# A four-layer graph network on one core: serial chains rebuilt, one product on ScalarE, node tables in three fp32r passes

**Profiler page.** One profiled execution on the slowest core, in us unless ns is written; L12 is line 12 of the kernel. 1 busy time (PEld: TensorE's weight loads), 2 busy tenths in 40 slices (PEclk: granted clock), 3 DMA queues, 4 the chain that ended last, 5 costly groups with the idle time before them and its releaser, 6 DMA issues.

```text
span 982.3 us, 13626 instructions
## 1 busy us (share of the span) xinstructions
PE 911.7 (93%) x5052; PEld 716.4 (73%) x5052; DVE 674.0 (69%) x1469; ACT 445.9 (45%) x793; POOL 191.0 (19%) x141
## 2 busy tenths in 40 slices
PE   4898997999977999999995799999999999999995
PEld 3666886888865887778664388888888888888852
DVE  8799975788786999999995555555454444554424
ACT  6435324555544677777662143333333333334311
POOL 1000003444461367766640000000000000000000
PEclk9989998999997999999999799999999999999998
DMA  8113222000002333633330200000000000030000
GB/s 281 44 66 133 94 85 97 17 17 9 10 22 93 117 120 114 212 120 122 93 106 13 73 22 12 11 12 11 11 12 11 11 11 12 12 139 1 1 1 21
DMA packets 27994, 58.11 MB, mean 59 GB/s; under 512 B 4404, under 2 KB 5012, under 8 KB 26776
## 3 DMA queue, kind: packets, MB, share of 16 engines
q1 hardware_dynamic: 27928, 57.24, 17.5%
HBM read 39.91 MB, written 17.32 MB: 58 GB/s over the span
## 4 chain that ended last, share of the span: by engine, by line
PE 81%; DVE 15%; ACT 2%; issue 1%; DMA 0%; DVEq 0%; SPq 0%; ACTq 0%
PE PS L786 15%; PE PS L787 15%; PE PS L1133 12%; PE PS L1150 6%; PE PS L1149 6%; PE PS L1148 6%; DVE MSG L1625 2%; PE PS L943 2%; PE PS L780 2%; PE PS L1136 1%; PE PS L1135 1%; PE PS L950 1%; PE PS L874 1%; PE PS L876 1%; PE PS L877 1%; PE PS L875 1%
## 5 line engine op out<-in xcount | busy, mean ns | idle before, releaser
L786 PE MATMUL PS<-MSG,EN 128*128 128x512 f32 x512 | 205.3, 401 | 8.4 <-DVE MSG L1625 7.4
L787 PE MATMUL PS<-MSG,EN 128*128 128x512 f32 x512 | 200.7, 392 | 0.0
L786 PEld LDWEIGHTS PS<-MSG,EN 128*128 128x128 f32 x512 | 96.6, 189 | 43.0 <-DVE MSG L1625 20.0
L1723 DVE TENSOR_TENSOR HT<-U,HT 128x512 fp32r<-128x512 f32 x64 | 44.3, 692 | 99.3 <-ACT U L744 99.3
L741 ACT ACTIVATE MSG<-U 128x512 fp32r<-128x512 f32 x64 | 40.5, 632 | 157.2 <-DVE U L1728 157.2
L787 PEld LDWEIGHTS PS<-MSG,EN 128*128 128x128 f32 x512 | 96.8, 189 | 19.1 <-issue 0.2
L1723 DVE TENSOR_TENSOR MSG<-U,MSG 128x512 fp32r<-128x512 f32 x64 | 44.3, 692 | 82.5 <-ACT U L744 82.5
L1148 PE MATMUL PS<-W2S,HT 128*128 128x512 f32 x256 | 99.6, 389 | 0.0
L1149 PE MATMUL PS<-W2S,HT 128*128 128x512 f32 x256 | 99.6, 389 | 0.0
L1150 PE MATMUL PS<-W2S,HT 128*128 128x512 f32 x256 | 99.6, 389 | 0.0
L477 POOL TENSOR_SCALAR ST<-src_row,node_col 128x512 fp32r<-128x512 uint8 x32 | 51.8, 1631 | 214.9 <-PE PS L950 150.0
(11 more groups left out here) (305 smaller groups left out, 1820.0 us busy)
## 6 DMA issues: line engine op xcount, KB each, us to landing
WN<-l_filter_w SPq DMA_DIRECT2D x64, 256.0 KB, 2.7
l_filter_w<-WN SPq DMA_DIRECT2D x32, 256.0 KB, 2.0
l_filter_w<-HT SPq DMA_DIRECT2D x32, 256.0 KB, 2.0
L<-in_ea64T SPq DMA_DIRECT2D x32, 128.0 KB, 2.8
EA<-in_ea20T SPq DMA_DIRECT2D x16, 192.0 KB, 2.6
LW<-in_L_W1ab SPq DMA_DIRECT2D x1, 2048.0 KB, 8.0
WN<-in_L_W SPq DMA_DIRECT2D x2, 1024.0 KB, 5.0
LW<-in_L_W SPq DMA_DIRECT2D x1, 2048.0 KB, 9.4
```

The source lines that it names most:

```text
L786: pe.matmul(o, lhsT, hi, start=start, stop=False, skip_group_check=skip)
L787: return pe.matmul(o, lhsT, lo, start=False, stop=stop, skip_group_check=skip)
L1723: tt(lo, l3_scratch(kind, n, j), f(hi), ALU.subtract).then_inc(sem(f"l3{kind}_lo"), 1)
```

**Timings so far.**

| what | value |
|---|---|
| time, median of 3 runs | 978.22 us (977.05 to 983.07) |
| the profiled execution's own time | 984.13 us |
| its span | 982.3 us |
| TensorE busy | 911.7 us (93%) |
| VectorE busy | 674.0 us (69%) |
| ScalarE busy | 445.9 us (45%) |
| GpSimd busy | 191.0 us (19%) |
| chain that ended last, by engine | PE 81%, DVE 15%, ACT 2% |
| mean granted TensorE clock | 0.969 |

**Computes.**

```python
h = jnp.maximum(_layernorm(x, axis=-1), 0.0)     # ahead of each layer
...
# third layer (F = 128), per edge: sj, vj = gathered rows, Yv = unit vector, W = filter of the edge
o0a = sj * Y0
o0b = jnp.einsum('efi,ei->ef', vj, Yv) / np.sqrt(3.0)
...
agg = jax.ops.segment_sum(x_ij, idx_i, num_segments=n)
S = agg[:, :2 * F] @ (W1_s / np.sqrt(2 * F))
V = jnp.einsum('nmi,mc->nci', agg[:, 2 * F:8 * F].reshape(n, 2 * F, 3), W1_v) / np.sqrt(2 * F)
S = shifted_softplus(S)
S = S @ (W2_s / np.sqrt(C))
V = jnp.einsum('nci,cd->ndi', V, W2_v) / np.sqrt(C)
...
# fourth layer
edge_feat = jnp.concatenate([x[src], x[dst], edge_attr], axis=-1)
h = mish(edge_feat @ W1 + b1)
messages = mish(h @ W2 + b2)
agg = jax.ops.segment_sum(messages, dst, num_segments=x.shape[0])
u = mish(jnp.concatenate([x, agg], axis=-1) @ W3 + b3)
out = u @ W4 + b4
y = x + out
return (y - mu) * jax.lax.rsqrt(var + LN_EPS) * gamma + beta
```

**Change tried.** It touches every serial stretch between the loops, the message of the third loop, and the computation of the fourth layer's node tables. The layer norms rectify ahead of the multiplication with the inverse deviation, and give out their halves singly; Newton's step has three instructions for four. The third layer's weights are scaled by GpSimd at the start, X is added to that layer's output on TensorE by a multiplication with the identity, and the norm reads the sum from PSUM. The diff, cut:

```diff
# names
+        l2_first = u(2304, 2, F)
+        W1_hi = flat(HT)[:, 4 * C:12 * C].rearrange("p (k c) -> p k c", k=8)
+        W1_lo = flat(HID).rearrange("p (k c) -> p k c", k=8)
+        h3_hi, h3_lo = (flat(MSG)[:, k * KC * N:(k + 1) * KC * N].rearrange("p (k n) -> p k n", k=KC) for k in range(2))
+        turned_bank = (4, 7, 0, 1)
+        V_bank = (3, 4, 7)
# sync
-            sp.wait_ge(sem("x_done"), layers)
-            sp.dma_start(out, X[:]).then_inc(sem("out"), 16)
-            sp.wait_ge(sem("out"), 16)
+            for h in range(NH):
+                sp.wait_ge(sem("x_done"), 4 + h)
+                sp.dma_start(out[:, h], X[:, h]).then_inc(sem("out"), 16)
+            sp.wait_ge(sem("out"), 16 * NH)
# gpsimd
+            for w, scale in ((W1sv[:, 0, 0], c * Y0), (W1sv[:, 0, 1], c / float(np.sqrt(3.0))), (W1sv[:, 1, 0], c),
+                             (W1sv[:, 1, 1], c * Y0), (W2sv[:], 1.0 / float(np.sqrt(F)))):
+                pool.tensor_scalar(w, w, scale, None, ALU.mult).then_inc(sem("l2_scaled"), 1)
...
+                def table_weights_low(k):
+                    pool.wait_ge(sem("l3_w1_hi"), k + 1)
+                    pool.tensor_tensor(W1_lo[:, k], LW[:, k], f(W1_hi[:, k]), ALU.subtract).then_inc(sem("l3_w1_lo"), 1)
                 for g in range(NG):
                     targets(g, g % 2, g >= 2)
                     columns(g, g % 2, g >= 2)
+                    if g in (11, 12, 13, 14):
+                        table_weights_low(2 * (g - 11))
+                        table_weights_low(2 * (g - 11) + 1)
# scalar, third loop
+                def table_weights_high(k):
+                    act.wait_ge(sem("in_L3_W1ab"), 16)
+                    act.activation(W1_hi[:, k], LW[:, k], ACT.Copy).then_inc(sem("l3_w1_hi"), 1)
+                def first_product(t):
+                    act.wait_ge(sem("l2_g_ps"), t + 1)
+                    act.activation(l2_first[:, t % 2], l2_bank(t)[:, F:2 * F], ACT.Copy,
+                                   scale=Yv[:, bass.ds(t, 1), 0]).then_inc(sem("l2_first"), 1)
...
                         outer(t, j % 2, not (start and j < 2))
+                        if t + 1 < T:
+                            first_product(t + 1)
                         high(t, j % 2, not (start and j < 2))
                         if loop_tile(t - 1) is not None:
                             filter_evict(loop_tile(t - 1))
+                        if t % 2 and 37 <= t < 53:
+                            table_weights_high((t - 37) // 2)
# tensor, behind the third loop
+                for h in range(NH):
+                    for k in range(4):
+                        src = X[:, h, 0:F] if k == 0 else X[:, h, F + k - 1:C:3]
+                        pe.matmul(bank(5 + h)[:, k * F:(k + 1) * F], ident[:], src, start=k == 0, stop=False,
+                                  skip_group_check=True)
                 scatter(T - 1, NG - 1, 1, G - 1, False, True)
...
-                node_mm(5, h3T, LW).then_inc(sem("l3_tab_ps"), 1)
-                node_mm(1, h3T, LW, w0=KC).then_inc(sem("l3_tab_ps"), 1)
+                def table(k0, w0):
+                    for h in range(NH):
+                        for k in range(KC):
+                            n = h3_hi[:, k, h * P:(h + 1) * P]
+                            pe.matmul(bank(k0 + h), n, W1_hi[:, w0 + k], start=k == 0, stop=False)
+                            pe.matmul(bank(k0 + h), n, W1_lo[:, w0 + k], start=False, stop=False)
+                    pe.wait_ge(sem("l3_h_lo"), 2)
+                    for h in range(NH):
+                        for k in range(KC):
+                            m = pe.matmul(bank(k0 + h), h3_lo[:, k, h * P:(h + 1) * P], W1_hi[:, w0 + k],
+                                          start=False, stop=k == KC - 1)
+                    m.then_inc(sem("l3_tab_ps"), 1)
+                table(1, 0)
+                pe.wait_ge(sem("x_done"), 3)
+                table(5, KC)
...
# tensor, fourth loop
-                body(0, 0)
+                edge_src(0, 0, 0)
+                edge_src(0, 0, 1)
+                pe.wait_ge(sem("l3_ready"), 2)
+                edge_dst(0, 0, 0)
+                edge_dst(0, 0, 1)
+                for m in range(2, G):
+                    edge_src(0, 0, m)
+                    edge_dst(0, 0, m)
# tensor, behind the fourth loop
+                node_in(1, 0, 2)
+                pe.wait_ge(sem("l3_copies"), 1)
+                turn(0, agg3)
+                pe.wait_ge(sem("l3_copies_act"), 1)
+                turn(1, agg3)
+                node_in(1, 2, KC)
+                pe.wait_ge(sem("l3_copies"), 2)
+                node_agg(0, 0, KC)
+                pe.wait_ge(sem("l3_copies_act"), 2)
+                node_agg(1, 0, 2)
+                pe.wait_ge(sem("l3_u"), 1)
+                turn(0, UA[0])
+                node_agg(1, 2, KC)
+                pe.wait_ge(sem("in_L3_W4"), 16)
+                pe.wait_ge(sem("l3_copies"), 3)
+                node_out(0, 0, 2)
+                pe.wait_ge(sem("l3_u"), 2)
+                turn(1, UA[0])
+                node_out(0, 2, KC)
+                pe.wait_ge(sem("l3_copies"), 4)
+                node_out(1, 0, KC)
# vector, norms
             def relu_norm(tag):
-                moments(tag, X)
-                for h in range(NH):
-                    last = ts(Hn[:, h], X[:, h], mv[:, h, 0:1], rs[:, 1, h:h + 1], ALU.subtract, ALU.mult)
-                chain(last)
-                ts(Hn[:], Hn[:], 0.0, None, ALU.max).then_inc(sem("h_ready"), 1)
+                moments(tag, lambda h: X[:, h])
+                for h in range(NH):
+                    last = ts(Hn[:, h], X[:, h], mv[:, h, 0:1], 0.0, ALU.subtract, ALU.max)
+                rsqrt(tag, last)
+                for h in range(NH):
+                    ts(Hn[:, h], Hn[:, h], rs[:, 1, h:h + 1], None, ALU.mult).then_inc(sem("h_ready"), 1)
# vector, second loop
+                        if t == 13:
+                            denominators()
+                        if t == 15:
+                            dve.wait_ge(sem("in_l1_affine"), 32)
+                            chain(with_beta(V[:, 2]))
# vector, third loop
-                    ts(m[:, 1], x[:, 1], y[:, 0:1], None, ALU.mult).then_inc(sem("l2_dot"), 1)
+                    dve.wait_ge(sem("l2_first"), t + 1)
...
-                    stt(m[:, 1], x[:, 2], y[:, 1:2], m[:, 1], ALU.mult, ALU.add).then_inc(sem("l2_dot"), 1)
+                    stt(m[:, 1], x[:, 2], y[:, 1:2], l2_first[:, q], ALU.mult, ALU.add).then_inc(sem("l2_dot"), 1)
# vector, ahead of the fourth loop
+                moments("n3", lambda h: bank(5 + h))
...
+                for q in range(2):
+                    dve.wait_ge(sem("l3_h"), q + 1)
+                    tt(h3_lo[:, 2 * q:2 * q + 2], h3T[:, 2 * q:2 * q + 2], f(h3_hi[:, 2 * q:2 * q + 2]),
+                       ALU.subtract).then_inc(sem("l3_h_lo"), 1)
+                for h in range(NH):
+                    new = bank(5 + h).rearrange("p (a b) -> p a b", a=4)
+                    cp(by_kind(X[:, h], 0), new[:, 0])
+                    last = cp(by_kind(X[:, h], 1), new[:, 1:4])
                 last.then_inc(sem("x_done"), 1)
                 dve.wait_ge(sem("in_L3_W2"), 16)
                 split(W2S[:, 0], W2S[:, 1], WN[:]).then_inc(sem("l3_w2split"), 1)
```

More of the change, by code:

```diff
@@ L760, in _ @@
                 act.preload_act_table_set("natural_log_exp_and_others")
-                norm("n3o")
+                for h in range(NH):
+                    norm_half(f"n3o{h}", h)
         @block.tensor
@@ L766, in transpose_nodes @@
             def transpose_nodes(tag, src, k0):
-                pe.wait_ge(sem("h_ready"), NORMS.index(tag) + 1)
-                for k in range(KC):
-                    for h in range(NH):
+                for h in range(NH):
+                    pe.wait_ge(sem("h_ready"), NORMS.index(tag) * NH + h + 1)
+                    for k in range(KC):
                         o = bank(k0 + k // 2)[:, (k % 2) * N + h * P:(k % 2) * N + h * P + P]
                         m = pe.transpose(o, src[:, h, k * P:(k + 1) * P], ident[:])
-                    if k % 2:
-                        m.then_inc(sem("turned_ps"), 1)
+                        if h and k % 2:
+                            m.then_inc(sem("turned_ps"), 1)
             def node_mm(k0, xT, w, nk=KC, w0=0, start=True, stop=True):
@@ L1063, in scatter @@
                                      start, stop)
+                        if stop and h == 0:
+                            m.then_inc(sem("l2_scat_h0"), 1)
                     m.then_inc(sem("l2_scat"), 1)
@@ L1095, in _ @@
-                pe.wait_ge(sem("l2_aggT_act"), 1)
-                pe.wait_ge(sem("in_l2_weights"), 80)
+                        if h and k % 2:
+                            m.then_inc(sem("l2_aggT_ps"), 1)
+                pe.wait_ge(sem("l2_scaled"), 5)
+                pe.wait_ge(sem("l2_copies_act"), 3)
                 for k in range(2):
```

(168 more changed lines are left out.)

100 lines of the change are left out of this document (54 added, 46 removed).

**Estimate beforehand.** Limits: TensorE in the third loop to about 455 us, then VectorE; from 524.43 to 561.85 us, serial waits. Terms 8 + 6 + 4 + 10 + 6 = 34 us, about 31 kept: 947 us, range 938 to 958.

**Effect.** Run time went down by 2.7%.

| | before | after |
|---|---|---|
| time, median of 4 runs | 980.64 us | 954.78 us (951.95 to 955.32) |
| ratio, with 95% interval | | 0.973 (0.9683 to 0.9778) |
| span of the profiled execution | 982.3 us | 953.5 us |
| mean granted TensorE clock | 0.969 | 0.98 |
| chain that ended last | followed over the whole span | followed back to 451 us only |

In a second series on one chip the two took 977.64 and 955.41 us, a ratio of 0.977 (0.9756 to 0.9785). The kernel is 22 to 26 us faster. The time lies in the stated range and the direction was right; the forecast gain of 31 us was too high.

What follows compares the result with a forecast made beforehand.

Steps and rivals of the forecast that it cites:

- The end: Behind the fourth loop, 949.86 to 979.24 us, serial by halves: interleaving and a norm for each half should save 10 us.
- The third loop, 8 us: One VectorE record per tile to ScalarE: 7 us in the late tiles, 1 or 2 us in the early, TensorE-limited ones.
- The copies and subtractions fit into idle time.: Third loop: ScalarE's eight weight copies and GpSimd's eight subtractions were to fit into those engines' idle time.
- The tables, 4 us: Fourth layer's node tables: three passes take 12 us for 16.42 us; VectorE's preparation then ends last, so 4 us counted.
- Copies, scaling and X on TensorE, 4 us: Between third loop and node tables: VectorE scaling (2.75 us) gone, copies split, X added on TensorE, products by part: 4 us.
- The norm, 2 us: Norm in the serial stretch from 524.43 us to the end of the node tables at 561.85 us: 2 us gained.
- The first layers, 6 us: The first norms, the denominators and beta in the second layer: some 6 us gained.
- The strongest way to the other side: Third loop: ScalarE delays VectorE 0.4 us in each of 64 tiles, GpSimd slows it, eating the rest: about 985 us.

**Why the prediction was right in the sum and wrong in some steps.**

The forecast was 947 us, with a range of 938 to 958 us, and faster; the kernel took 954.78 us, 25.9 us less than before. The main cause of the measured gain is that serial stretches were shortened by interleaving halves and dividing copies: 9.4 us from the last edge products to the end, 6.0 us between the third loop's last scatter and the norm behind it, 4.5 us from the first turn to the fourth loop, 4.1 us ahead of the third loop. For the largest, the end, a run shows it: with the end alone put back the kernel took 963.3 us on a chip where the kernel before took 978.99 us, a gain of 15.7 us; the kernel after took 955.4 us on a chip where the kernel before took 977.64 us, a gain of 22.2 us. For the others it is read from the traces; no run puts one of them back as a whole. To this the first product on ScalarE adds 9.6 us in the third loop, 7.3 us of it from the ninth tile on, and the weights' splitting takes back 4.3 us.

- **The end.** Forecast as 10 us by interleaving the halves and a norm for each; measured as 9.4 us between the traces, 8.7 us in the trace with the end alone put back, and 6.5 to 7.9 us in time. This step held.
- **The third loop, 8 us.** The forecast gave 7 us to the last 20 tiles and 1 or 2 us to the early ones, taken as bound by TensorE because it showed busy for 134.92 of 135.00 us. Both steps failed, and that their sum came near the measured 5.3 us is luck. The early tiles, up to the 44th, gained 5.4 us (4.0 us in a second profile), the last 20 nothing: 65.4 us before, 65.5 us after. In the early tiles TensorE did 387 instructions before and 399 after, in the same 90 us at the same granted clock; four tiles took 13.12 us before, with TensorE's filter products and without them, and 12.69 us after. VectorE's chain had been setting the pace, with some 3% of room on TensorE by these counts. In the last 20 tiles the product is worth 3.9 us when nothing is split: in VectorE's chain its 0.35 us and the next multiplication's 0.33 us became 0.42 us together, and while filter products last four tiles still take 12.69 us. The splitting took these 3.9 us back. With the product back on VectorE, all else kept, the loop from the ninth tile on took 185.8 us in place of 177.3 us, and the kernel 964.2 us.
- **"The copies and subtractions fit into idle time."** That step failed too, the other way. They are idle time of GpSimd, but beside its subtraction with two operands VectorE's subtraction, 1.22 us, takes 2.3 us, four times over. Splitting makes the loop 4.3 us longer, or 4.2 us with the product on VectorE; with a one-operand instruction in GpSimd's place 3.1 us of the 4.3 are gone. The Trainium skill, page "SBUF — State Buffer", section "Who interferes with whom", states that a VectorE instruction with two SBUF inputs contends with a GpSimd instruction that reads SBUF. The trace agrees for the subtraction: where VectorE's (1.22 us alone) meets a pair of GpSimd's (1.3 us alone), GpSimd's first ended at 460.0 us, VectorE's at 461.13, GpSimd's second at 462.28, each nearly its own length after the one before. Beside GpSimd's instructions with one tensor operand, which also read SBUF, it shows less: VectorE's took 1.21 to 1.40 us beside the one-hot comparisons, where GpSimd's own went from 0.92 to as much as 2.00 us, and 1.21 to 1.63 us beside the multiplication by a constant, which it overlapped almost wholly (457.89 to 459.52 us against 457.72 to 459.33). There the measurement decides.
- **The tables, 4 us.** The size was near (4.5 us from the first turn to the fourth loop), and the reason given, that VectorE's preparation ends last there, is what the chain of waits shows from 533 to 546 us; in a second profile of the same kernel the tables ended last, with the fourth loop no earlier (16.6 us after the first turn in place of 16.5). But the three passes themselves are only 2.0 us of that stretch. They were priced at 0.24 us each, from a stretch at a granted clock of 1.00, 12 us in all; here TensorE had been idle for 4.7 us, the granted clock was 0.50 (1.2 GHz) from 529.9 to 536.2 us, passes took 0.43 us each in that time, and all 48 took 13.2 us. As a whole they lose: with fp32 tables and no splitting the kernel took 952.0 us, 3.4 us less than with them, and 4.8 us less when each is set against the kernel before on its own chip. The forecast priced the passes and their splitting apart and so counted as a gain what was a loss.
- **Copies, scaling and X on TensorE, 4 us.** Measured as 6.0 us won behind the last scatter and 2.6 us lost ahead of it. The eight products that add X were taken as free; they held up the last scatter by their 2.5 us. Put one half ahead of each of the two scatters before, they rode mostly in TensorE's waits, the last scatter ended 2.3 us earlier and the kernel took 952.4 us, 3.0 us less.
- **The norm, 2 us.** Measured as 0.1 us from its first instruction to the first turn. Newton's step lost an instruction, but the centring ahead of it, four instructions out of PSUM, ran to 528.73 us (527.76 + 0.97) and ended last, not ScalarE's root.
- **The first layers, 6 us.** Nothing was worked out for this term. Measured as 4.1 us to the third loop, and as 3.3 to 5.6 us over the seven profiles that have the new first layers, against one of the kernel before; no run isolates it.

The strongest way to the other side was that ScalarE, between gather and product, would hold VectorE up by 0.4 us in each tile. It came in part and cost little: VectorE waited 21 times for ScalarE's product, 8.7 us in all, and never behind the start of the 44th tile; but from 350 to 440 us TensorE's instructions followed each other 0.226 us apart all the same (399 in 90.00 us), and with the product on ScalarE and no splitting the loop is 9.6 us shorter. GpSimd slowing VectorE, the second half of that sentence, did come, at 4 x 1.1 us.

What stays open: 1.2 us of the splitting's 4.3 us (ScalarE's eight copies, or what the one-operand instruction still costs) were not told apart; one profile to the next, this loop differs by 1.3 us, all of it in the first eight tiles, where the granted clock differs too (0.91 and 0.88 from 311 to 331 us).

**What to carry to other kernels.**

An engine that shows busy all the time is not yet the limit: count its instructions in one stretch of both traces, or look whether the loop's pace changes where that engine's work ends (here four tiles took 13.12 us on both sides of it). Idle time of GpSimd wasn't free for a subtraction that reads two tensors while VectorE, which sets the pace, reads two as well (2.3 us in place of 1.22 us); price it by the instruction that runs beside it. When two parts of a change belong together, as here the passes and the splitting that they need, sum them as one term and run the kernel without both: a gain where the tables stand hid a larger loss in the loop ahead of them.

**What the runs showed of the hardware.**

A GpSimd subtraction of 128x512 with two operands took 1.3 to 2.3 us, and VectorE's 128x1024 subtraction beside it 2.3 us in place of 1.22 us, with ends one after the other; beside a GpSimd multiplication by a constant of the same size VectorE took 1.21 to 1.63 us, and beside one-hot comparisons 1.21 to 1.40 us. At a granted clock of 1.00 a fp32 product of 128x512 took two records and 0.86 us in the chain (3.43 us for eight records, four products), an fp32r one 0.23 us; so three fp32r passes cost 0.69 us in place of 0.86 us, a gain of a fifth, before anything is paid for the splitting. With the clock low for a part of it, the node tables took 13.2 us in place of 16.5 us, a fifth as well.
